# Decoder layer on eight cores: norm vectors spread over 128 partitions, in another place of TensorE's opening

## The edit

The row buffer is cleared on all partitions by POOL, and both spreads are products over 128 partitions, of which only row 0 of the buffer is not zero. They now stand behind the transposes and the second fillers. The transfers of the norm vectors and of the bias rows move from ACT's queue to SP's, behind the input weight; SP waits for both clearings before it issues them. ACT rounds the input weight and x before it copies the spread vectors.

```diff
 (SP)
                 sp.dma_start(wp_raw, dram3(t["L0_attn_Wp"])).then_inc(s["wp_in"], 16)
+                sp.wait_ge(s["row_cleared"], 2)
+                sp.dma_start(ln_row[0:1, :], t["attn_ln"].partition_broadcast(1)).then_inc(s["ln_in"], 16)
+                for i, row in enumerate((0, 32)):
+                    sp.dma_start(bo_raw[row:row + 1, :], t["bo_rows"][i:i + 1]).then_inc(s["bo_in"], 16)
                 sp.dma_start(c_diag, t["c_diag"]).then_inc(s["cdiag_in"], 16)
 (POOL)
-                nc.gpsimd.memset(bo_raw[lower, :], 0.0).then_inc(s["bo_cleared"], 1)
+                nc.gpsimd.memset(ln_row, 0.0).then_inc(s["row_cleared"], 1)
+                nc.gpsimd.memset(bo_raw[lower, :], 0.0).then_inc(s["row_cleared"], 1)
 (ACT)
                 act.dma_start(tab[:, :], t["tab"]).then_inc(s["tab_in"], 16)
-                act.dma_start(ln_row[0:1, :], t["attn_ln"].partition_broadcast(1)).then_inc(s["ln_in"], 16)
-                act.wait_ge(s["bo_cleared"], 1)
-                for i, row in enumerate((0, 32)):
-                    act.dma_start(bo_raw[row:row + 1, :], t["bo_rows"][i:i + 1]).then_inc(s["bo_in"], 16)
...
+                weight("wp")
+                x_rounded(0)
                 for i, (row, bk) in enumerate(((beta, 6), (gamma, 1))):
                     act.wait_ge(s["ln_made"], i + 1)
                     rounded(row, bank[bk][:, :], s["ln_kept"])
-                weight("wp")
-                x_rounded(0)
-
                 act.wait_ge(s["bo_in"], 32)
                 rounded(bo_rows[lower, :], bo_raw[lower, :], s["rows_hi"])
 (PE)
-                    nc.tensor.matmul(bank[bk][:, :], one_rows[0:1, :].bitcast(F32), ln_row[0:1, cols], start=True, stop=True).then_inc(s["ln_made"], 1)
+                    nc.tensor.matmul(bank[bk][:, :], one_rows[:, :].bitcast(F32), ln_row[:, cols], start=True, stop=True).then_inc(s["ln_made"], 1)
...
                 warmed(WARM[0])
                 pe.wait_ge(s["tab_in"], 16)
+                first_transposed()
+                warmed(WARM[1])
                 pe.wait_ge(s["ln_in"], 16)
                 row_spread(6, slice(D, 2 * D))
-                first_transposed()
                 row_spread(1, slice(0, D))
-                warmed(WARM[1])
                 ssm_in(0)
```

More of the change, by code:

```diff
@@ L233, in build @@
             "enc0_in enc1_in s2c_in e1a_in e1b_in bias_in e2_in c2s_in dec0_in dec1_in stored "
-            "bo_cleared ln_made ln_kept ones zero_rows ct_zero cleared half_set rows_hi rows_lo lam0 w2_made w_hi w_lo pool_lo b1_lo prep_hi prep_lo dve_step mv var rstd mv2 var2 rstd2 "
+            "row_cleared ln_made ln_kept ones zero_rows ct_zero cleared half_set rows_hi rows_lo lam0 w2_made w_hi w_lo pool_lo b1_lo prep_hi prep_lo dve_step mv var rstd mv2 var2 rstd2 "
             "xT_made xT_hi xT_lo cT_made cT_hi cT_lo xp_made u h h_hi h_lo out_made xb z zg neg r_nmr x1 "
```

## The program it belongs to

```python
def attn(x):                       # the stage in which the change acts
    xp = x @ Wp + bp
    y = ssm(xp)                    # scan over time, then C_param
    z = y @ Wo + bo + x
    return (z - mean(z)) / sqrt(var(z) + eps) * ln_gamma + ln_beta
x = layernorm(x + attn(x))
x = layernorm(x + cross_attention(x, ctx))     # correlations by Fourier products
x = layernorm(x + moe_ffn(x))
```

## Where the time went without the edit

| what | value |
|---|---|
| median of 3 runs | 203.36 us (203.34 to 204.09) |
| profiled execution, its own time | 203.8 us |
| its span on the slowest core | 202.0 us (other cores from 200.5) |
| PE busy | 188.6 us, 93% of the span |
| DVE, ACT, POOL busy | 141.6, 114.7, 78.4 us |
| PE's share of the chain that ended last | 89% |
| granted TensorE clock, each stretch of 0 to 60 us | 1.00 |
| mean busy share of the DMA engines, 5 to 35 us | 0.8 to 1.0 in nearly every slice |
| transfers: wp_raw 256 KB, cin 512 KB (the faster of two), issue to landing | 5.9, 7.5 us |
| PE idle between its first fillers and the first spread | 0.99 us, ended by the table's transfer |

### Its profile

The page is one execution under the profiler, slowest core; times in us unless marked ns, Lnnn a source line. Parts: engine busy times, 40 slices in busy tenths (PEclk is TensorE's granted clock), DMA queues, the critical chain, the costliest instruction groups (busy, mean ns, idle before and its releaser), DMA issues.

```text
span 202.0 us, 2821 instructions; the slowest of 8 cores (200.5 to 202.0 us)
## 1 busy us (share of the span) xinstructions
PE 188.6 (93%) x1027; PEld 157.4 (78%) x1027; DVE 141.6 (70%) x282; ACT 114.7 (57%) x187; POOL 78.4 (39%) x62
## 2 busy tenths in 40 slices
PE   4999999999899999999999999899999999999930
PEld 2576987998788899878999889677788777788930
DVE  1037999579757998995938733678897865566653
ACT  2175638866964300725789956747877739712320
POOL 3400868389972569400110000806687500011221
PEclk9999999999999999999999999999999999999995
DMA  6899999000059849999200000000000000001111
GB/s 156 216 339 302 305 329 318 33 5 0 0 105 185 128 114 216 218 185 329 90 0 5 0 0 0 0 3 0 2 2 3 0 0 0 0 3 52 52 52 54
DMA packets 12196, 19.20 MB, mean 95 GB/s; under 512 B 2643, under 2 KB 4883, under 8 KB 12182
## 3 DMA queue, kind: packets, MB, share of 16 engines
q1 hardware_dynamic: 11936, 18.88, 35.8%
q10 hardware_dynamic: 150, 0.11, 0.4%
q0 software_dynamic: 96, 0.03, 0.1%
HBM read 17.93 MB, written 1.05 MB: 94 GB/s over the span
## 4 chain that ended last, share of the span: by engine, by line
PE 89%; DVE 3%; ACT 2%; DMA 2%; issue 2%; POOLq 0%; POOL 0%; DVEq 0%
PE bank L830 34%; PE bank L820 22%; PE bank L1018 11%; PE bank L981 6%; PE bank L961 3%; PE bank L925 3%; DMA tab<-in_tab_dram 2%; PE bank L1025 2%; PE bank L974 2%; PE bank L883 2%; PE bank L1031 1%; PE bank L848 1%; PE bank L838 1%; PE bank L1006 1%; DVE eh L1532 1%
## 5 line engine op out<-in xcount | busy, mean ns | idle before, releaser
L437 POOL TENSOR_TENSOR dec_lo<-dec_raw,dec_hi 128x2048 fp32r<-128x2048 f32 x2 | 9.2, 4608 | 31.1 <-DVE act L1257 23.4
L1018 PE MATMUL bank<-gT,enc_hi 128*128 128x256 f32 (+1 forms) x104 | 18.7, 310 | 0.3 <-ACT gT L530 0.3
L428 POOL TENSOR_TENSOR rstd<-var,mhalf 128x1 f32<-128x1 f32 x8 | 4.4, 551 | 33.7 <-DVE var L1568 33.7
L1018 PEld LDWEIGHTS bank<-gT,enc_hi 128*128 128x128 f32 x104 | 14.9, 191 | 1.4 <-DVE x L1410 0.6
L1257 DVE TENSOR_TENSOR act<-sig,act 128x512 fp32r<-128x512 f32 (+1 forms) x11 | 7.1, 642 | 11.5 <-ACT sig L718 11.4
L830 PE MATMUL bank<-k,e1b 128*128 128x512 f32 (+1 forms) x36 | 13.4, 380 | 0.5 <-DVE k L1495 0.5
L1532 DVE SCALAR_TENSOR_TENSOR eh<-bank,eh 128x512 fp32r<-128x512 f32 x16 | 10.7, 685 | 3.5 <-ACT eh L746 3.4
L830 PE MATMUL bank<-k,e1a 128*128 128x512 f32 (+1 forms) x36 | 12.9, 368 | 0.0
L1532 DVE SCALAR_TENSOR_TENSOR act<-bank,act 128x512 fp32r<-128x512 f32 x16 | 11.0, 690 | 2.4 <-ACT act L746 2.3
L530 ACT ACTIVATE oN<-bank 128x512 fp32r<-128x512 f32 x4 | 2.4, 599 | 17.5 <-PE bank L974 17.5
L746 ACT ACTIVATE eh<-bank 128x512 fp32r<-128x512 f32 x16 | 9.5, 600 | 4.7 <-PE bank L830 4.7
(11 more groups left out here) (239 smaller groups left out, 539.9 us busy)
## 6 DMA issues: line engine op xcount, KB each, us to landing
enc_raw<-in_L_ffn_enc_w_dram SPq DMA_DIRECT2D x2, 1024.0 KB, 10.1
e1a_raw<-in_L_ffn_e_w_dram SPq DMA_DIRECT2D x2, 1024.0 KB, 12.5
dec_raw<-in_L_ffn_dec_w_dram SPq DMA_DIRECT2D x2, 1024.0 KB, 17.1
cin<-in_ctx_dram SPq DMA_DIRECT2D x2, 512.0 KB, 11.2
wk_raw<-in_L_xattn_wk_dram SPq DMA_DIRECT2D x1, 1024.0 KB, 12.0
wv_raw<-in_L_xattn_wv_dram SPq DMA_DIRECT2D x1, 1024.0 KB, 15.1
wq_raw<-in_L_xattn_wq_dram SPq DMA_DIRECT2D x1, 1024.0 KB, 16.3
wo_raw<-in_L_xattn_wo_dram SPq DMA_DIRECT2D x1, 1024.0 KB, 16.3
```

The source lines that it names most:

```text
L437: nc.gpsimd.tensor_tensor(lo, raw, hi, ALU.subtract).then_inc(s["pool_lo"], 1)
L1018: mm = nc.tensor.matmul(enc_bank(k, tokens)[:, tokens], enc[i][:, c, here], gT[:, j, c, tokens], start=(i, j, c) == (0, 0, 0), stop=j == 1 ...
```

## Timing with the edit

New time over old: 0.9897, so faster.

The changed kernel took 201.81 us (median of 10 executions, 200.71 to 204.09) against 203.68 us for the kernel before (10 executions, 203.28 to 204.21). The ratio is 0.9897, with a 95% interval of 0.9862 to 0.9932: faster by about 1.0%. In half of the changed kernel's executions one single core showed a mean granted clock of 0.971 to 0.981 and had a span 2.6 to 4.5 us above the mean of the other seven. Every ratio here leaves out executions more than 1.5% above the fastest of their kernel; of the changed kernel these are 203.9 and 204.09 us, and with them in, the ratio of the means is 0.992.

What follows compares the result with a forecast made beforehand. PE, 93% busy and 89% of the chain, was taken to bound the kernel, its opening mostly carried to the end. The sum was 203.4 less 2.0 to 2.3 us; the forecast was 201.3 us, range 200.2 to 203.3.

Steps and rivals of the forecast that it cites:

- the gain of the opening: In PE's opening: spreads cost 2.6 instead of 4.0 us, ssm_in(0) 1.4 instead of 2.6, a gain of 2.6 us.
- the later case: In PE's opening: if transposes don't count as full-height work, the speed doubles near 12 us and the gain is some 1.7.
- one-row spreads don't count as work that brings the speed up: In PE's opening: spreads using one row of 128 ahead of the fillers don't help bring back full speed, 4.8 us after fillers began.
- the speed comes back near 10 us: In PE's opening: full-height work runs from the table's landing at 5.07 us; by the same 4.8 us the speed doubles near 10.
- later inputs take 0.3 us off: Clearing and small issues land later inputs up to 1.8 us later; the second x could hold its transposes; 0.3 us off the gain.

## Looking back

### Why the prediction was right, and which of its terms were wrong

The main cause of the outcome is the height of the spreads. As products over one row of 128, the two spreads kept TensorE from its full speed, or took it away again, on six of eight cores of a trace; over all 128 partitions they took it from none. With the whole change made but the spreads left at one row the kernel took 204.66 us, 0.5% slower than before; with full height it took 201.81 us, 1.0% faster. The new order has a share that the slowest core hides: with one-row spreads it brought the mean span of the cores from 201.3 to 199.6 us, and full height then to 198.1. The prediction named the height, reading the half speed from operations that took twice as long ahead of about 15.8 us as behind, and forecast 201.3 us, 2.0 to 2.3 us less; 1.87 us were measured. That the time came out so well is in part luck: the gain of the opening and what was to be taken off it were both too small and nearly cancelled, and the lower end of the sum doesn't follow from its terms (the later case, 1.7 less 0.3, gives 1.4 us and not 2.0).

- **That one-row spreads don't count as work that brings the speed up: right in its effect, though no row then told the height from the order.** In the kernel with one-row spreads behind the fillers the speed stayed away over them on three cores; on three others the granted clock fell to 0.50 although PE was busy throughout. Two kept it (the input projection took 1.70 us there), so one-row products do not always take the speed. The Trainium skill, page "TensorE: Matmul & The Clock Gate", section "What's actually happening", says that half rate is the default state and that activity releases it; the traces agree with the two levels, and they show a fall behind one-row products in which PE had not been idle.
- **That the speed comes back near 10 us: too late.** On the slowest core of the profiled execution it came near 5.6 us, on the others between about 5.5 and 9.3 us. The term had taken 4.8 us from a single core of the kernel before, counted from the start of full-height work behind the spreads (on core 7 of that trace the input projection took 1.87 us, near its 1.70 at full speed, so there the speed came some 2 us sooner), and had given nothing to the first fillers. With the first fillers left out no core ran the second fillers at full speed, and with them three did, within 2 us of the start of the transposes; that points to the first fillers counting, but leaving them out cost no time that could be told (201.15 us). With the earlier speed the c_diag product, behind the input projection, began 3.9 us sooner in the mean (11.0 against 14.9 us; in three traces with the same full-height opening at 11.5 to 11.9), where the sum had 2.6.
- **That later inputs take 0.3 us off: far too little.** The issues moved by half of what was forecast (the `c_diag` transfer went out at 3.13 us, not near 3.9, and that of the second sequence's x 0.85 us later than before), but PE had arrived 3.9 us sooner. Five of eight cores waited 0.65 to 1.15 us for this x, one of them had already waited 1.86 us for the first context, and the output projection of the stage began 3.1 us sooner, not 3.9. This lead was carried to the end of each core: the mean span fell by 3.0 us, from 201.0 to 198.0 us.
- **The clock lost by waiting was missing from the sum.** The medians differ by 1.87 us, not 3.0. The executions without a core of low clock have a median of 200.92 us, 2.8 us less than before; the others, five of ten, took 202.4 to 204.1 us. With the second x issued behind the key weight, seven cores waited 2.6 to 4.9 us and their granted clock fell to 0.50 for several us, while the one that waited 1.8 us kept it, and the kernel took 206.9 us; with the second x issued ahead of the Fourier table the kernel took 200.67 us and no execution over 201.2. In the changed kernel itself such a fall was not caught in a trace, only in the cores' mean clocks, so for those five executions it is the likely cause and not a shown one.
- **The order and the small transfers.** The height alone, in the old order, gave 0.6% (202.76 us), since the first spread waited for its transfer (0.65 to 2.4 us) and the input projection for the input weight's rounding (0.6 to 0.9 us); in the changed kernel's trace the first wait is gone and the second is left on one core, 0.39 us. Whether the small transfers are issued by SyncE or ScalarE made no difference that could be told (0.9897 and 0.9889).

### What to carry to other kernels

A broadcast product from a single partition takes no less time than one from all of them and can cost the speed of what stands behind it: clear the other rows and use the full height, above all in the opening. When PE gets through an opening sooner, look at once at the next transfer it will meet; the input that used to land in time becomes the limit. Here, issuing one input ahead of a table that is used later brought the gain from 1.0% to 1.6%. Which of the eight cores is slowest depends on how the landings fall out, so read the waits of all cores, and the mean span beside the slowest: with one-row spreads the new order gained 1.8 us in the mean, and the kernel was yet 0.5% slower.

### What the runs showed of the hardware

- The granted clock reads 1.00 at the start of the traces, while operations take twice their later time: eight transposes 1.97 us against 1.04. Only falls that come later are seen in it, as 0.50. The Trainium skill, page "TensorE: Matmul & The Clock Gate", section "Seeing it yourself", warns that the recorded clock events are not fully reliable; here durations were the better witness.
- The moment at which the speed came differed between cores with nearly the same work, by more than 3 us in the changed kernel: in one execution the second fillers took 1.40 us on one core and 2.48 us on another.
- A one-row product of 512 columns saves no time against one of 128 rows at either speed: when PE was fast, two took 1.98 us from one row and 1.88 us at full height; when it was slow, one took 2.07 us from one row and 2.05 us at full height. By the distance between starts the one-row product is even the slower: from the first spread to the c_diag product, all at full speed, 3.45 us against 3.15; one slow spread 2.0 us against 1.85. So some 0.3 us of what the height is worth is not the speed.
